# Final sums moved from GpSimd to TensorE and VectorE, with GpSimd issuing four second-use loads

**Profile.** How to read it: one execution, slowest core, us unless ns; L and a number is a source line. 1 busy time by engine, 2 the same in 40 slices (tenths; PEclk the granted TensorE clock), 3 DMA queues, 4 the chain that set the end, 5 groups by cost and what they waited for, 6 DMA issues and landing times.

```text
span 437.7 us, 8743 instructions
## 1 busy us (share of the span) xinstructions
PE 395.0 (90%) x2330; PEld 288.0 (66%) x2330; DVE 374.1 (85%) x1375; ACT 303.3 (69%) x704; POOL 292.8 (67%) x312
## 2 busy tenths in 40 slices
PE   7789899999999997889899999999989999999830
PEld 7577778888888784456455566677766768655420
DVE  5789999998889999889799887888877898989987
ACT  3578788889999864646677777778677687744300
POOL 4000377777777777777777777777777777766960
PEclk9899999999999999999999999999999999999975
DMA  7991128332222328732776668786768875119996
GB/s 220 311 229 33 43 75 169 77 99 79 81 75 73 101 78 229 229 127 82 219 213 179 201 182 272 264 254 212 255 216 285 272 238 192 56 48 362 371 253 168
DMA packets 61458, 77.94 MB, mean 178 GB/s; under 512 B 8928, under 2 KB 42592, under 8 KB 61408
## 3 DMA queue, kind: packets, MB, share of 16 engines
q1 hardware_dynamic: 52960, 59.92, 47.2%
q0 software_dynamic: 8448, 17.45, 11.5%
HBM read 50.45 MB, written 26.72 MB: 176 GB/s over the span
## 4 chain that ended last, share of the span: by engine, by line
PE 56%; DVE 21%; SPq 7%; issue 6%; ACT 5%; DMA 3%; POOL 0%; DVEq 0%; POOLq 0%; ACTq 0%
PE bank L1156 22%; PE bank L1177 7%; PE bank L1151 6%; PE bank L1016 4%; PE bank L1070 4%; DVE stats L602 3%; PE bank L1101 2%; DMA arena<-wpack 2%; DVE acc L649 2%; SPq L328 2%; PE bank L1132 2%; SPq L329 2%; DVE arena L632 1%; DVE r_idx L676 1%; DVE acc L821 1%
## 5 line engine op out<-in xcount | busy, mean ns | idle before, releaser
L948 POOL DMA_INDIRECT res<-o_sb,ids_of x136 | 134.5, 989 | 41.5 <-issue 41.2
L942 POOL DMA_INDIRECT disp<-ynb_all,slot x96 | 95.2, 992 | 72.8 <-DVE slot L708 44.1
L1156 PE MATMUL bank<-xT,wt 128*128 128x512 f32 x160 | 75.4, 593 | 1.6 <-DMA wt<-wpack 1.6
L1156 PE MATMUL bank<-ynT,shared_w 128*128 128x512 f32 x128 | 58.9, 595 | 0.0
L530 ACT ACTIVATE o_sb<-o_sb,xg_all 128x128 f32<-128x128 f32 x136 | 43.2, 390 | 0.3
L799 DVE SCALAR_TENSOR_TENSOR act<-lin,glu 128x512 f32<-128x512 f32 x50 | 40.1, 801 | 1.6
L1156 PEld LDWEIGHTS bank<-xT,wt 128*128 128x128 f32 x160 | 27.3, 191 | 21.0 <-issue 15.8
L942 POOL DMA_INDIRECT disp<-xg_all,slot x32 | 31.9, 996 | 9.8 <-issue 9.8
L521 ACT ACTIVATE glu<-gate_act 128x512 f32<-128x512 f32 x50 | 31.3, 626 | 7.9 <-DVE gate_act L781 7.8
L1156 PEld LDWEIGHTS bank<-ynT,shared_w 128*128 128x128 f32 x128 | 22.5, 191 | 19.6 <-issue 19.1
L515 ACT ACTIVATE xT<-bank 128x512 f32<-128x512 f32 x34 | 20.3, 598 | 15.4 <-PE bank L1016 14.9
(11 more groups left out here) (219 smaller groups left out, 992.3 us busy)
## 6 DMA issues: line engine op xcount, KB each, us to landing
wt<-wpack SPq DMA_DIRECT2D x20, 386.0 KB, 4.2
arena<-wpack SPq DMA_DIRECT2D x20, 386.0 KB, 4.3
xg_all<-disp SPq DMA_DIRECT2D x25, 260.0 KB, 4.1
ynb_all<-wpack SPq DMA_DIRECT2D x16, 386.0 KB, 4.3
acc<-in_x SPq DMA_DIRECT2D x16, 256.0 KB, 5.4
arena<-res SPq DMA_DIRECT2D x8, 512.0 KB, 5.6
xg_all<-res SPq DMA_DIRECT2D x8, 512.0 KB, 5.9
out<-acc SPq DMA_DIRECT2D x16, 256.0 KB, 3.9
```

The source lines that it names most:

```text
L942: pool.indirect_dma_start(out=disp, out_offset=bass.IndirectOffsetOnAxis(ap=slot[:, n, k, c:c + 1], axis=0), in_=ynb[b][:, k, c], in_offse ...
L948: pool.indirect_dma_start(out=res, out_offset=bass.IndirectOffsetOnAxis(ap=ids_of[:, j % 16, c:c + 1], axis=0), in_=o_sb[j % NO][:, c], in ...
L1156: pe.matmul(bank[k][:], w[:, k * P:(k + 1) * P], x, start=True, stop=True).then_inc(up_mm, 1)
```

**Timings so far.**

| what | value |
|---|---|
| median of three runs | 440.65 us |
| the profiled execution's own time | 439.47 us |
| its span in the trace | 437.7 us |
| PE busy | 395.0 us (90%) |
| DVE (VectorE) busy | 374.1 us (85%) |
| ACT (ScalarE) busy | 303.3 us (69%) |
| POOL (GpSimd) busy | 292.8 us (67%) |
| chain that ended last | PE 56%, DVE 21%, SyncE's queue 7%, issue 6%, ACT 5% |
| mean granted TensorE clock | 0.976 of full speed |

**Reference program.**

```python
x = x + attn(layernorm(x), Wq, bq, Wk, bk, Wv, bv, Wo, bo)   # linear attention, chunks of 128
x = x + ffn(layernorm(x), ...)

# inside ffn, D = F = 128, E = 8, TOP_K = 2
scores = softmax(xt @ gate_w.T)
idx = top_k(scores + gate_b, 2)[1]
weights = take_along_axis(scores, idx, axis=-1)
h1 = einsum('td,efd->etf', xt, w1) + b1[:, None, :]
h3 = einsum('td,efd->etf', xt, w3) + b3[:, None, :]
a = swiglu(h1 * h3)
y = einsum('etf,edf->etd', a, w2) + b2[:, None, :]
routed = einsum('te,etd->td', cw, y)         # cw: the two weights of each token
shared = swiglu((xt @ sw1.T + sb1) * (xt @ sw3.T + sb3)) @ sw2.T + sb2
return routed + shared
```

**Patch.** VectorE's additions for batches 0 to 5 stand inside the last four units (1, 2, 1 and 2 batches), those for 6 to 9 behind the last unit. TensorE adds the returned rows of batches 12 to 15 as identity products in the accumulation of their shared `down`; those four batches get buffers of their own, in the memory of `o_sb`. TensorE sums batches 10 and 11 after the last unit into banks 0 and 1, and ScalarE copies them out. GpSimd adds nothing; it issues the loads of batches 8 to 11, each behind the sum that frees its buffer. In `down`, the wait for the activation stands behind the bias product. The last two calls of `weigh`, both of shared units, where it does nothing, are gone.

```diff
-EARLY = 9
+AT_END, IN_UNIT = 10, 12
+BESIDE = [1, 2, 1, 2]
...
-        o_sb = [sb(f"o_sb{i}", [P, CH, D]) for i in range(NO)]
+        o_all = sb("o_all", [P, NO, CH, D])
+        o_sb = [o_all[:, i] for i in range(NO)]
+        o_flat = o_all[:].rearrange("p j c d -> p (j c d)")
+        back += [o_flat[:, 2 * i * TOK:2 * (i + 1) * TOK].rearrange("p (c k d) -> p c k d", k=TOP_K, d=D) for i in range(NB - IN_UNIT)]
...
+        def back_of(n):
+            return n % 8 if n < IN_UNIT else 8 + n - IN_UNIT
...
             def wait_out(n):
-                if n < EARLY:
-                    sp.wait_ge(early_out, n + 1)
+                if n < AT_END:
+                    sp.wait_ge(added, n + 1)
+                elif n < IN_UNIT:
+                    sp.wait_ge(end_out, n - AT_END + 1)
                 else:
-                    sp.wait_ge(late_out, n - EARLY + 1)
+                    sp.wait_ge(rows_done, unit_of_batch(n) + 1)
 
             def results_in(n):
-                if n >= 8:
-                    wait_out(n - 8)
-                sp.dma_start(back[n % 8][:], res_b[n]).then_inc(back_in[n % 8], 16)
+                sp.dma_start(back[back_of(n)], res_b[n]).then_inc(back_in[back_of(n)], 16)
+
+            def results_out(n):
+                wait_out(n)
+                sp.dma_start(out_b[n], x_chunks(n)).then_inc(stored, 16)
 
             for j in range(R - NO, R):
                 sp.wait_ge(scattered[j % NO], scattered_in(j))
-            for n in range(8):
+            for n in [0, IN_UNIT, 1, IN_UNIT + 1, 2, 3, IN_UNIT + 2, 4, IN_UNIT + 3, 5, 6, 7]:
                 results_in(n)
-            for n in range(NB):
-                wait_out(n)
-                if n + 8 < NB:
-                    results_in(n + 8)
-                sp.dma_start(out_b[n], x_chunks(n)).then_inc(stored, 16)
+            for n in range(NB - IN_UNIT):
+                results_out(n)
+            for n in range(NB - IN_UNIT):
+                if NB - IN_UNIT + n < sum(BESIDE):
+                    results_out(NB - IN_UNIT + n)
+                results_out(IN_UNIT + n)
+            for k in range(IN_UNIT - AT_END):
+                results_out(sum(BESIDE) + k)
+                results_out(AT_END + k)
+            for n in range(sum(BESIDE) + IN_UNIT - AT_END, AT_END):
+                results_out(n)
             sp.wait_ge(stored, 16 * NB)
...
-            weigh(NU - 2)
-            weigh(NU - 1)
+            for n in range(AT_END, IN_UNIT):
+                act_e.wait_ge(end_mm, n - AT_END + 1)
+                act_e.activation(x_chunks(n), bank[n - AT_END][:].rearrange("p (c d) -> p c d", d=D), ACT.Copy).then_inc(end_out, 1)
...
-            def add_choice(n, k):
-                if k == 0:
-                    dve.wait_ge(back_in[n % 8], 16 * (n // 8 + 1))
-                    dve.wait_ge(rows_done, unit_of_batch(n) + 1)
-                else:
-                    dve.wait_ge(first_added, n - EARLY + 1)
-                dve.tensor_tensor(x_chunks(n), x_chunks(n), back[n % 8][:, :, k], ALU.add).then_inc(late_out if k else first_added, 1)
+            def add_results(n):
+                dve.wait_ge(back_in[n] if n < 8 else again_in[n - 8], 16)
+                dve.wait_ge(rows_done, unit_of_batch(n) + 1)
+                dve.tensor_tensor(x_chunks(n), x_chunks(n), back[back_of(n)][:, :, 0], ALU.add).then_inc(first_added, 1)
+                dve.wait_ge(first_added, n + 1)
+                dve.tensor_tensor(x_chunks(n), x_chunks(n), back[back_of(n)][:, :, 1], ALU.add).then_inc(added, 1)
...
+                if u >= NU - len(BESIDE):
+                    k = u - (NU - len(BESIDE))
+                    for n in range(sum(BESIDE[:k]), sum(BESIDE[:k + 1])):
+                        add_results(n)
             take_rows(NU - 2)
             take_rows(NU - 1)
-            for n in range(EARLY, NB):
-                add_choice(n, 0)
-                add_choice(n, 1)
+            for n in range(sum(BESIDE), AT_END):
+                add_results(n)
...
             for r in range(R):
                 scatter(r)
-            for n in range(EARLY):
-                add_pair(n)
-                add_routed(n)
+            for j in range(R - NO, R):
+                pool.wait_ge(scattered[j % NO], scattered_in(j))
+            for n in range(8, IN_UNIT):
+                pool.wait_ge(added, n - 8 + 1)
+                pool.dma_start(back[n % 8][:], res_b[n]).then_inc(again_in[n - 8], 16)
...
             def down(u):
                 kind, i = units[u]
                 r = u % 2
-                pe.wait_ge(act_ready, u + 1)
                 if u >= 2:
                     pe.wait_ge(rows_done, u - 1)
                 if kind == "s":
                     bias_rows(bank[4 + r][:].rearrange("p (c d) -> p c d", d=D), R_SB2)
+                    if i >= IN_UNIT:
+                        pe.wait_ge(back_in[back_of(i)], 16)
+                        for k in range(TOP_K):
+                            pe.matmul(bank[4 + r][:].rearrange("p (c d) -> p c d", d=D), ident[:], back[back_of(i)][:, :, k], start=False, stop=False)
+                pe.wait_ge(act_ready, u + 1)
...
+            def sum_batch(n):
+                pe.wait_ge(h_used, 2 * NU)
+                pe.wait_ge(rows_done, unit_of_batch(n) + 1)
+                pe.wait_ge(again_in[n - 8], 16)
+                dst = bank[n - AT_END][:].rearrange("p (c d) -> p c d", d=D)
+                pe.matmul(dst, ident[:], x_chunks(n), start=True, stop=False)
+                pe.matmul(dst, ident[:], back[back_of(n)][:, :, 0], start=False, stop=False)
+                pe.matmul(dst, ident[:], back[back_of(n)][:, :, 1], start=False, stop=True).then_inc(end_mm, 1)
+
+            for n in range(AT_END, IN_UNIT):
+                sum_batch(n)
```

More of the change, by code:

```diff
@@ L237, in block_kernel @@
         scattered = [sem(f"scattered{i}") for i in range(NO)]
-        back_in = [sem(f"back_in{i}") for i in range(8)]
+        back_in = [sem(f"back_in{i}") for i in range(8 + NB - IN_UNIT)]
         left_ready = sem("left_ready")
-        summed, first_added, stored = sem("summed"), sem("first_added"), sem("stored")
-        early_out, late_out = sem("early_out"), sem("late_out")
+        first_added, stored = sem("first_added"), sem("stored")
+        again_in = [sem(f"again_in{i}") for i in range(IN_UNIT - 8)]
+        added, end_mm, end_out = sem("added"), sem("end_mm"), sem("end_out")
         def x_chunks(n):
@@ L812, in take_rows @@
                     dve.tensor_copy(ids_of[:, r % 16], xg[r % 8][:, :, D])
-                    dve.tensor_tensor(o_sb[r % NO][:], got, b2, ALU.add).then_inc(rows_done, 1)
-            def add_choice(n, k):
-                if k == 0:
-                    dve.wait_ge(back_in[n % 8], 16 * (n // 8 + 1))
-                    dve.wait_ge(rows_done, unit_of_batch(n) + 1)
-                else:
-                    dve.wait_ge(first_added, n - EARLY + 1)
-                dve.tensor_tensor(x_chunks(n), x_chunks(n), back[n % 8][:, :, k], ALU.add).then_inc(late_out if k else first_added, 1)
+                    dve.tensor_tensor(o_sb[r % NO], got, b2, ALU.add).then_inc(rows_done, 1)
+            def add_results(n):
[4 more added lines that the diff above has]
+                dve.tensor_tensor(x_chunks(n), x_chunks(n), back[back_of(n)][:, :, 1], ALU.add).then_inc(added, 1)
             norm_stats(0, 0)
@@ L950, in scatter @@
                                             in_=o_sb[j % NO][:, c], in_offset=None).then_inc(scattered[j % NO], 16)
[L952 to L959, removed]
             pool.affine_select(out=causal[:], in_=causal[:], compare_op=ALU.is_ge, fill=0.0, base=0,
```

**Predicted.** The last 44 us were taken as bound by VectorE, then its additions behind the last unit. Units gain about nothing, six fewer additions save 4.0 us, stores give back 0.8: 3.2 us gained, 437.4 us, range 434.5 to 440.6.

**Effect.** The edit saved 0.71% of the run time.

The changed kernel takes 437.33 us (median; 436.07 to 437.54) beside 440.39 us for the kernel before on the same chip: a ratio of 0.9929, 95% interval 0.9903 to 0.9955. The forecast was 437.4 us. The profiled execution has a span of 434.0 us, against 437.7 us before.

What follows compares the result with a forecast made beforehand.

Steps and rivals of the forecast that it cites:

- GpSimd's additions stretch VectorE: Last 44 us: VectorE's clip and activation no longer stretch from 0.43 and 0.69 to about 1.47 and 1.63 us.
- The last units gain about nothing: Last four units: identity products make each cost TensorE 6.35 us against 5.85 before; TensorE ends near 425 us as before.
- The sums behind the last unit: After the last unit: VectorE runs eight additions instead of fourteen, 4.0 us less, ending near 431; TensorE's six products, 5.4 us.
- The store burst: Queue at the end: twelve stores, 3.1 MB, from about 422 us take 8.7 us at 359 GB/s; 0.8 us given back.
- The ways to slower: At the end: TensorE's clock halves (end products 10.8 us) or GpSimd's loads queue late; kernel at 442.5 us, slower 0.12.

**Why the time was right, and which steps were not.**

**The main cause.** The kernel went from 440.39 to 437.33 us because VectorE has eight additions left behind the last unit where it had fourteen, and the others went to places that cost nothing there. In the two traces the last addition ends 5.5 us earlier: 4.0 us are the six additions fewer, 1.5 us the last rows, which are taken sooner. Behind it 1.8 us come back at the stores. All this was possible only because GpSimd no longer adds beside VectorE. With 18 additions put back on GpSimd, on scratch data and with everything else as in the changed kernel, the time was 444.5 us: about 7 us more (437.16 us on the same chip for the changed kernel with its four loads issued by SyncE), and 0.8% above the kernel before.

**GpSimd's additions stretch VectorE: right.** The forecast said that the clip and the activation go back from 1.47 and 1.63 us to 0.43 and 0.69. They did. The Trainium skill, "SBUF — State Buffer", section "Who interferes with whom", says that GpSimd shares a pair of SBUF ports with VectorE as an exclusive lock, taken by VectorE's two-port modes and, against a GpSimd operation that reads SBUF, by its operations with two SBUF inputs. The traces agree: with GpSimd adding, clips went from 0.43 to as much as 1.57 us and additions of two SBUF operands from 0.69 to as much as 1.87, while an addition with one operand in a bank kept its 0.68.

**The last units gain about nothing: right for the units, wrong for the tail behind them.** A unit with identity products was put at 6.35 us and measured 6.27, and VectorE did fit beside it. But TensorE was expected to end near 425 us, as before, and ended at 423.45. The forecast counted from 400.5 us three units of 6.35 us, 19.05 us in all, and the last one's tail, to which it gave no number; ending at 425 leaves 5.45 us for it. The trace has, from 400.71 us, a plain unit of 4.54 us, two of 6.27 and two `down` groups of 2.83, because no `up` products stand between the last two: 22.74 us, to 423.45. So the tail was too long by 2.6 us, and what stands before it too short by 0.9. With that the last rows came 1.5 us sooner than before, and the additions ended at 429.5 us, not near 431.

**The sums behind the last unit: right in size.** Eight additions took 5.3 us where fourteen had taken 9.3. TensorE's six products for batches 10 and 11 took 5.3 us (5.4 forecast) and ScalarE's second copy ended at 429.23 us, beside VectorE's end.

**The store burst: right in kind, wrong in size.** The forecast saw that batch 4's store holds back those of batches 12, 5, 13 and on until about 422 us, so that twelve stores come out together. It priced them with the 359 GB/s that the queue had moved in the 24 us up to 421 us of the kernel before, 8.7 us, and gave back 0.8 us, an allowance that no sum of its own yields: at that rate the burst would have been over at 430.7 us, before the last addition. The failed step is the rate. That stretch moved mostly loads; the stores moved at 283 to 288 GB/s with the queue full, so 3.15 MB took 3.15 / 0.285 = 11.0 us from 421.2 us, to about 432.2, and the span ended at 434.0. The rate could have been read ahead of time: in the kernel before, the queue moved only 287 GB/s at 98% busy from 421 to 426 us, where stores made up more of it. The end came 4.5 us behind the last addition where it had been 2.7: 1.8 us given back, not 0.8.

**The two misses cancel, and that is luck.** The additions ended 5.5 us earlier instead of 4, and 1.8 us came back instead of 0.8: 3.7 us in the profiled execution, 3.1 in the medians, against 3.2 forecast. The time was right with two terms off by 1.0 to 1.5 us in opposite directions.

**What sets the end now: the stores, shown by leaving work out.** With all sums behind the last unit left out the time was 437.77 us, no better than with them. With the last twelve stores halved it was 434.32 us, and with both 432.58 us. From the last rows taken to the end of the span the four kernels (unaltered, no sums, half stores, both) needed 9.8, 9.9, 8.4 and 5.5 us. Additions behind the last unit no longer cost anything while the store burst stands. Whether storing in order of readiness gives some of it back stays open: 435.75 us, with times from 432.65 to 438.62, and one profile in which that distance was 0.9 us shorter.

**The ways to slower did not occur.** TensorE's granted clock was to fall to half under the end products. It was 1.00, the 2.4 GHz level, from 421 to 426 us, and TensorE had been busy without a gap up to then; in the kernel before, where TensorE had stood idle for 4.5 us ahead of its last `down`, it was 0.50. The eight `down` products of the last unit, before and after:

```profile
423.07 1.91 PE L1177 MATMUL bank<-shared_w,act 128*128 128x128 f32 x8
```

```profile
422.38 1.05 PE L1200 MATMUL bank<-shared_w,act 128*128 128x128 f32 x8
```

That too is part of the 1.5 us by which the last rows came sooner; no run separates it from the rest. The other way to slower was that GpSimd's loads queue late. It issued the last of the four at 415.49 us, and none of the eight additions and six products behind the last unit waited for a load.

**Who issues the loads: nothing.** With SyncE issuing the four second-use loads at the same moments (within 0.4 us), the kernel took 437.16 us. The Trainium skill, "DMA: Bandwidth & Descriptors", section "Issuing engines are not separate DMA queues", says that transfers of all issuing engines run on the same 16 DMA engines and interleave; the run is in line with it.

**What to carry to other kernels.**

Before giving a second engine work beside VectorE, look at whether VectorE's durations grow while it runs: 18 additions that seemed free on GpSimd cost about 7 us. When work is moved away from the end, price the stores that follow with a rate that the trace shows for the same kind of transfer, and look at the order in which one queue waits: a store that waits early holds back all that are ready behind it. An omission that gains nothing says what hides it only when it is repeated with the suspected cover thinned; here a gain of nothing became 1.7 us in the medians. And a forecast can hit the time while two of its terms are off: compare the terms, not only the sum.

**What had not been expected of the hardware.**

With the queue full in both cases, stores of 256 KB (packets of 512 bytes in the trace) moved 283 to 288 GB/s, while the stretch of mostly 512 KB loads (packets of 4096 bytes) moved 411 to 418 GB/s. The direction does not make the difference: at the start of the same kernel the input is loaded in transfers of 256 KB, with packets of 512 bytes, and these loads moved 293 and 290 GB/s with the queue full. Their stretches (the last two numbers are the queue's share and GB/s):

```profile
12.00:15.00 3.00, 1.68 (x11) 1.12 (x9) 2.16 (x13) 2.97 (x8) 0.00 (x0) 1.00 1.22 293
15.00:18.00 3.00, 1.83 (x17) 1.83 (x18) 2.89 (x14) 2.20 (x5) 0.00 (x0) 1.00 1.21 290
```

The rate goes with the short packets; packet length and size of the transfer were not varied one without the other.

Stores also issued slowly into the full queue. With no sums behind the last unit, where all data were ready at 425.2 us, before half of the twelve had been issued, each of the last eight took SyncE 0.84 to 0.89 us to issue; a store issued while the queue had room took as little as 0.37.

GpSimd's additions do not stretch the same VectorE operation each time. In the kernel before it was mostly the clip of `lin` and the activation (1.48 and 1.64 us); with the scratch additions it was mostly the clip of `gate_act` (1.57) and less the clip of `lin` (1.00), and the activation kept its 0.69 us in three of the four last units. What is hit seems to hang on how the two engines fall together, so one stretched duration is no fixed price.
